# Recurrent block with gated FFN on eight cores: the down projection of tiles 2 to 8 as seven block products, four places for the first tile's weight sums

**Profile.** One profiled execution on the slowest core, in us unless ns is written; L12 is line 12 of the kernel. 1 busy time (PEld: TensorE's weight loads), 2 busy tenths in 40 slices (PEclk: granted clock), 3 DMA queues, 4 the chain that ended last, 5 costly groups with the idle time before them and its releaser, 6 DMA issues.

```text
span 1203.9 us, 22728 instructions; the slowest of 8 cores (1198.5 to 1203.9 us)
## 1 busy us (share of the span) xinstructions
PE 1167.9 (97%) x7760; PEld 757.7 (63%) x7760; DVE 607.7 (50%) x857; ACT 347.5 (29%) x661; POOL 622.2 (52%) x560
## 2 busy tenths in 40 slices
PE   3789999999999999999999999999999999999998
PEld 2335444886458854688447874488645885468843
DVE  3292842666246652666416664266624665266620
ACT  3134132331323331333313323233133333133301
POOL 2062237564546627466284653656454662746624
PEclk9989999999999999999999999999999999999999
DMA  8978761985248842588317872198524983238601
GB/s 273 239 284 210 246 169 58 268 258 176 54 134 255 258 111 67 173 263 257 80 53 232 258 230 53 55 275 259 166 54 135 257 262 106 64 119 247 196 12 59
DMA packets 80880, 208.34 MB, mean 173 GB/s; under 512 B 35712, under 2 KB 35712, under 8 KB 78208
## 3 DMA queue, kind: packets, MB, share of 16 engines
q1 hardware_dynamic: 68448, 154.69, 44.9%
q0 software_dynamic: 9728, 42.73, 11.4%
q10 hardware_dynamic: 2592, 9.48, 2.0%
HBM read 177.78 MB, written 26.21 MB: 169 GB/s over the span
## 4 chain that ended last, share of the span: by engine, by line
PE 94%; DMA 3%; DVE 1%; issue 1%; ACT 0%; DVEq 0%; SPq 0%; ACTq 0%
PE pb L297 42%; PE pb L358 28%; PE pb L250 10%; PE pb L338 9%; PE pb L277 5%; DMA sums<-wbuf 2%; DMA xbuf<-xe 1%; DVE hbT L614 0%; DVE u L627 0%; DVE pu L624 0%; ACT xnb L404 0%; DVE guT L569 0%; ACT xnbT L412 0%; PE pb L224 0%; DVE xbuf L717 0%
## 5 line engine op out<-in xcount | busy, mean ns | idle before, releaser
L358 PE MATMUL pb<-wdfull,hbT 128*128 128x512 bf16 x1536 | 332.8, 379 | 0.0
L297 PE MATMUL pb<-tsum,wbuf 128*128 128x256 f16 x2688 | 320.9, 273 | 0.0
L297 PEld LDWEIGHTS pb<-tsum,wbuf 128*128 128x128 f16 x2688 | 262.4, 98 | 31.4
L358 PEld LDWEIGHTS pb<-wdfull,hbT 128*128 128x128 bf16 x1536 | 150.3, 98 | 181.2
L297 PE MATMUL pb<-xnbT,wbuf 128*128 128x256 f16 x2016 | 248.9, 273 | 1.1 <-DVE u L627 0.4
L297 PEld LDWEIGHTS pb<-xnbT,wbuf 128*128 128x128 f16 x2016 | 196.6, 98 | 27.4 <-issue 3.2
L802 POOL TENSOR_TENSOR wbuf<-wbuf 128x1024 f16<-128x1024 f16 x84 | 178.4, 2124 | 32.7 <-DMA wbuf<-wgu_t 28.4
L569 DVE TENSOR_TENSOR_SCAN guT<-lam_sb,carry,guT 128x512 bf16<-128x512 f32 x64 | 88.0, 1388 | 181.5 <-ACT guT L423 180.8
L810 POOL TENSOR_TENSOR hbT<-c,silu 128x256 bf16<-128x256 f32 x84 | 56.3, 670 | 210.1 <-ACT silu L448 208.7
L828 POOL TENSOR_TENSOR c<-c,s_sb 128x512 bf16<-128x512 bf16 x64 | 77.4, 1209 | 160.8 <-ACT c L484 155.2
L448 ACT ACTIVATE silu<-c 128x256 bf16<-128x256 f32 x252 | 104.4, 414 | 128.0 <-DVE c L642 82.7
(11 more groups left out here) (69 smaller groups left out, 853.9 us busy)
## 6 DMA issues: line engine op xcount, KB each, us to landing
wbuf<-sums SPq DMA_DIRECT2D x84, 768.0 KB, 5.7
wbuf<-wgu_t SPq DMA_DIRECT2D x84, 512.0 KB, 5.4
wbuf<-wgu_t SPq DMA_DIRECT2D x84, 256.0 KB, 5.8
out<-xbuf POOLq DMA_DIRECT2D x31, 512.0 KB, 3.0
xbuf<-xe POOLq DMA_DIRECT2D x7, 2048.0 KB, 9.7
wdfull<-wgu_t SPq DMA_DIRECT2D x12, 1024.0 KB, 19.7
sums<-wbuf ACTq DMA_DIRECT2D x12, 768.0 KB, 8.6
wdfull<-wd_t POOLq DMA_DIRECT2D x6, 1024.0 KB, 11.4
```

The costliest lines, as they stand in the source:

```text
L297: ins = eng.matmul(bank[:, half * 256:half * 256 + 256], w[:, half * 512 + kc * 128:half * 512 + kc * 128 + 128], rhs(kc), start=(first an ...
L358: ins = eng.matmul(pb[b][:, 0:512], hbT[:, c * T + m * 128:c * T + m * 128 + 128], wdfull[:, c * D + n * 512:c * D + n * 512 + 512], start ...
```

**Timings so far.**

| what | value |
|---|---|
| time, median of 3 runs (lowest, highest) | 1209.02 us (1206.14, 1211.57) |
| the profiled execution: its time, its span | 1205.44 us, 1203.9 us |
| TensorE busy | 1167.9 us, 97% of the span |
| VectorE busy | 607.7 us, 50% |
| ScalarE busy | 347.5 us, 29% |
| GpSimd busy | 622.2 us, 52% |
| share of the chain of waits: TensorE, DMA | 94%, 3% |
| share of the chain: groups (L297), down (L358) | 42%, 28% |
| GpSimd, one combine of a block: product, sum (L828, L830) | 1209 ns, 1254 ns |
| GpSimd, one residual sum (L781) | 2167 ns |

**Reference program.**

```python
xn = layernorm(x)
u = xn @ W_in.T + b_in
h[t] = exp(lambda_log) * h[t-1] + gamma * u[t]        # scan over the rows
s = h @ W_out.T + b_out + xn
gate = xn @ (w_gate / 127).T
up = xn @ (w_up / 127).T
g = silu((silu(gate) * up) @ (w_down / 127).T)
out = x + s * g
```

**Modification.** In tiles 2 to 8 the down projection becomes seven products of 2x2 blocks: the hidden activations are split in token and hidden halves, the weights in hidden and output halves, and each product runs for two token halves of 128 rows with 12 steps of 512 columns. Four sums of weight blocks (T1 to T4) are formed once, in tiles 1 and 2, in place in `wdfull`; three plain weight blocks (W21, W11, W22) are loaded from HBM in every tile into the weight buffers of the groups. VectorE forms four sums of the activations per tile and adds the products up; ScalarE copies one pair of banks. The hidden activations and the down weights become float16, with a factor of 2^-14 put into the evictions of the groups. The first tile's weight sums get four places instead of two, three instead of six loads are issued at the start, and the load of `winT` is issued two groups later. GpSimd's residual sums come before the combines, the token sums between the additions.

```diff
-        def down(k, b):
...
+        def down(k):
...
+            for m in range(2):
+                product(m, 2, a22, stay(T4), True)
+            eng.wait_ge(s_b[0], 16 * (k - 1))
+            for m in range(2):
+                product(m, 4, a11, stream(0), True)
+            eng.wait_ge(s_hs, n_hs(k, 2))
+            for m in range(2):
+                product(m, 6, s2, stay(T2), True)
+            eng.wait_ge(s_b[1], 16 * (k - 1))
+            for m in range(2):
+                eng.wait_ge(s_cp, n_cp(k, m))
+                product(m, 4, a12, stream(1), False)
+            eng.wait_ge(s_hs, n_hs(k, 3))
+            for m in range(2):
+                eng.wait_ge(s_e, n_e(k, E_U2 + m))
+                product(m, 6, s3, stay(T3), True)
+            eng.wait_ge(s_sev, n_s(k, 7))
+            for m in range(2):
+                product(m, 0, s1, stay(T1), True)
+            eng.wait_ge(s_b[2], 16 * (k - 1))
+            for m in range(2):
+                eng.wait_ge(s_e, n_e(k, E_C22A + m))
+                product(m, 0, s4, stream(2), False)
```

The new functions of VectorE:

```diff
+        def first_down():
+            eng.wait_ge(s_down, 4)
+            for i in range(3, 6):
+                eng.wait_ge(s_wd[i], 16)
+            weight_tokens(T1, W12, W11, ALU.subtract, 0, 12)
+            weight_tokens(T4, W21, W22, ALU.subtract, 0, 12)
+            eng.drain()
+            weight_tokens(T4, T4, T1, ALU.add, 0, 12)
+        def late_weights(i):
...
+            weight_tokens(T3, W22, W12, ALU.subtract, 2 * i, 2)
+            eng.drain()
+            weight_tokens(T2, W22, T1, ALU.subtract, 2 * i, 2)
+        def h_sum(k, i):
+            if i == 1:
+                eng.wait_ge(s_l, n_l(end(k), L_H21))
+                eng.wait_ge(s_p, last_p(end(k)))
+                eng.drain()
+                eng.tensor_add(hs1, h4[:, 0, 1], h4[:, 1, 1]).then_inc(s_hs, 1)
+            elif i == 2:
+                eng.drain()
+                eng.tensor_sub(hs2, hs1, h4[:, 0, 0]).then_inc(s_hs, 1)
+            elif i == 3:
+                eng.tensor_sub(h4[:, 0, 1], h4[:, 0, 0], h4[:, 0, 1]).then_inc(s_hs, 1)
+        def down(k):
+            def add(dst, bank, u, w=slice(0, 512)):
+                eng.tensor_add(dst[:, w], pb[bank][:, w], u[:, w]).then_inc(s_e, 1)
+            h_sum(k, 3)
+            for m in range(2):
+                eng.wait_ge(s_cp, n_cp(k, m))
+                eng.wait_ge(s_down, n_q(k, Q6, m))
+                add(pu[m], 6 + m, pu[m])
+            eng.wait_ge(s_down, n_q(k, Q2, 1))
+            eng.drain()
+            eng.tensor_sub(h4[:, 1, 0], h4[:, 1, 0], hs2).then_inc(s_e, 1)
+            eng.drain()
+            for m in range(2):
+                eng.wait_ge(s_down, n_q(k, Q7, m))
+                add(u3[m], 6 + m, pu[m])
+                eng.drain()
+                if m == 1:
+                    eng.wait_ge(s_dsilu, n_b(k, 4))
+                add(cdn, 2 + m, u3[m])
+                if k < NT:
+                    token_sum(k + 1, m)
+            for m in range(2):
+                eng.wait_ge(s_down, n_q(k, Q5, m))
+                add(u3[m], m, u3[m])
+                if k < NT:
+                    token_sum(k + 1, 2 + m)
+            for m in range(2):
+                eng.wait_ge(s_down, n_q(k, Q3, m))
...
+                    add(pu[m], m, pu[m])
```

The first tile's places and loads, the streams, and GpSimd's order:

```diff
+LEAD = 3
...
-            if g >= 2:
-                eng.wait_ge(s_st[G % 2], 16 * (g // 2))
+            if g >= 4:
+                eng.wait_ge(s_st[g % 4], 16 * (g // 4))
...
+        def stream_down(k):
+            eng.wait_ge(s_p, last_p(end(k) - 1))
+            eng.dma_start(bpiece(1), wd_t[:, W21 * 6144:W21 * 6144 + 6144]).then_inc(s_b[1], 16)
+            eng.wait_ge(s_p, last_p(end(k)))
+            eng.dma_start(bpiece(0), wd_t[:, W11 * 6144:W11 * 6144 + 6144]).then_inc(s_b[0], 16)
+            if k < NT:
+                for j in range(4):
+                    transpose(k + 1, j)
+            eng.wait_ge(s_down, n_q(k, Q1, 1))
+            eng.dma_start(bpiece(2), wd_t[:, W22 * 6144:W22 * 6144 + 6144]).then_inc(s_b[2], 16)
...
-        for g in range(NFIRST):
+        for g in range(LEAD):
             load_first(g)
...
-            if g == 1:
+            if g == 3:
                 eng.dma_start(winT[:, :], win_t[:, :]).then_inc(s_win, 16)
...
+            elif k < NT:
+                for j in range(4):
+                    residual(k + 1, j)
```

More of the change, by code:

```diff
@@ L3 @@
 import numpy as np
-import ml_dtypes
 import concourse.bass as bass
@@ L25 @@
 NSETUP = 16 * 4
-BORD = (2, 3, 0, 1, 4, 5, 6, 7)
+HSC = 2.0 ** -14
+BORD = (2, 4, 6, 0, 3, 5, 7, 1)
+BORDW = (0, 2, 4, 6, 5, 7, 1, 3)
 G_WTR = 7
@@ L53 @@
 NFIRST = 6
+LEAD = 3
 P1, P6, P5, P7, P2, P3, P4 = range(1, 8)
 G1, U1, G2, U2 = range(1, 5)
+W11, W21, W12, W22 = range(4)
+T1, T4, T3, T2 = range(4)
+NTW = 3 + 12
+Q4, Q1, Q6, Q2, Q7, Q5, Q3 = range(7)
+E_U2, E_S4, E_U3A, E_C21A, E_U3B, E_C21B, E_C22A, E_C22B, E_C12A, E_C12B = 1, 3, 4, 5, 6, 7, 8, 9, 10, 11
 D_U2, D_U4, D_C22, D_H11, D_C12, D_C21 = range(1, 7)
@@ L122, in build_nc @@
     dummy_sb = sb("dummy_sb", [128, 1], F32)
+    h4 = hbT[:, :].rearrange("p (i c j t) -> p i j c t", i=2, j=2, t=256)
+    hs1 = guT[:, :].bitcast(F16)[:, 0:12 * 256].rearrange("p (c t) -> p c t", t=256)
+    hs2 = tsum[:, 0:12 * 256].rearrange("p (c t) -> p c t", t=256)
+    u3 = (u4, c21)
+    cdn = silu[:, :].bitcast(F32)
     xw = xbuf[0]
@@ L144, in build_nc @@
     s_wb = [sem("s_wb_even"), sem("s_wb_odd")]
-    s_st = [sem("s_st_even"), sem("s_st_odd")]
+    s_st = [sem(f"s_st{i}") for i in range(4)]
     s_p, s_d, s_a, s_l = sem("s_p"), sem("s_d"), sem("s_a"), sem("s_l")
@@ L180, in slot, with new_sums, wblk, bpiece @@
         return wbuf[G % 2][:, i * SLOT:(i + n) * SLOT]
+    def new_sums(g, i, n=1):
+        c = 3 * (g // 2 % 2) + i - S2
+        return wbuf[g % 2][:, c * SLOT:(c + n) * SLOT]
     def first(g, i, n=1):
         c = 4 * (g % NFIRST)
-        return wdfull[:, c * D:(c + 4) * D].bitcast(F16)[:, i * SLOT:(i + n) * SLOT]
+        return wdfull[:, c * D + i * SLOT:c * D + (i + n) * SLOT]
     n_s = lambda k, b: 8 * (k - 1) + b + 1
     n_r = lambda k, m: 4 * (k - 1) + m + 1
-    n_b = lambda k, b: 8 * (k - 1) + BORD.index(b) + 1
+    bord = lambda k: BORD if k == 1 else BORDW
+    n_b = lambda k, b: 8 * (k - 1) + bord(k).index(b) + 1
+    n_q = lambda k, i, m: 8 + 14 * (k - 2) + 2 * i + m + 1
+    last_down = lambda k: 8 + 14 * (k - 1)
+    n_e = lambda k, i: 11 * (k - 2) + i
+    n_cp = lambda k, m: 2 * (k - 2) + m + 1
+    n_hs = lambda k, i: 3 * (k - 2) + i
     n_carry = lambda k: k + 1
+    def wblk(i, c, n=1):
+        return wdfull[:, (i * 12 + c) * 512:(i * 12 + c + n) * 512]
+    def bpiece(i):
+        return wbuf[0 if i == 1 else 1][:, 0:12 * 512]
     def width(k):
@@ L269, in plain_group @@
                                                 (F_A21, F_A22, 0), (F_A21, F_A22, 1))):
+                if g == G_WTR and i == 2:
+                    eng.wait_ge(s_tev_a, n_tev(0, 0))
+                    eng.wait_ge(s_tev_v, n_tev(0, 0))
                 if g == G_WIN and i == 2:
@@ L360, in down, with product @@
                     hbT[:, c * T + m * 128:c * T + m * 128 + 128],
-                    wdfull[:, c * D + n * 512:c * D + n * 512 + 512],
+                    wblk(2 * n + c // 12, c % 12),
                     start=(c == 0), stop=(c == NHC - 1))
             ins.then_inc(s_down, 1)
+        def down(k):
+            a11 = lambda c, m: h4[:, 0, 0, c, m * 128:(m + 1) * 128]
+            a12 = lambda c, m: h4[:, 1, 0, c, m * 128:(m + 1) * 128]
+            a22 = lambda c, m: h4[:, 1, 1, c, m * 128:(m + 1) * 128]
+            s1 = lambda c, m: hs1[:, c, m * 128:(m + 1) * 128]
+            s2 = lambda c, m: hs2[:, c, m * 128:(m + 1) * 128]
+            s3 = lambda c, m: h4[:, 0, 1, c, m * 128:(m + 1) * 128]
+            s4 = a12
+            stream = lambda i: lambda c: bpiece(i)[:, c * 512:(c + 1) * 512]
+            stay = lambda i: lambda c: wblk(i, c)
+            def product(m, bank, a, b, first):
+                for c in range(12):
+                    ins = eng.matmul(pb[bank + m][:, 0:512], a(c, m), b(c),
+                                     start=(first and c == 0), stop=(c == 11),
+                                     skip_group_check=True)
+                ins.then_inc(s_down, 1)
+            eng.wait_ge(s_d, last_d(end(k)))
+            eng.wait_ge(s_l, n_l(end(k), L_H21))
+            eng.wait_ge(s_tw, NTW)
+            for m in range(2):
[21 more added lines that the diff above has]
+                product(m, 0, s4, stream(2), False)
         eng.wait_ge(s_id, 16)
@@ L380, in tensor_prog @@
             project_out(k)
+            if k >= 2:
+                down(k)
+                continue
             for b in BORD:
-                down(k, b)
+                plain_down(b)
     def scalar_prog(eng):
@@ L468, in group, with down_copy @@
                 eng.wait_ge(s_l, n_l(G - 1, L_H21))
-            gate(512, c21)
-        def down_silu(k, b):
```

(146 more changed lines are left out.)

99 lines of the change are left out of this document (55 added, 44 removed).

**Estimate beforehand.** TensorE was taken to bound the kernel, its stages following without gaps. 1209 - 36.3 (fewer products) + 14 (TensorE waiting) + 2 (tile 2 and tail) - 7 (first tile) = 1181.7, stated as 1181 us, range 1166 to 1198.

**Outcome.** The kernel now needs 3.5% more time.

The changed kernel took 1256.61 us (median of 5 runs, 1245.58 to 1288.47) against 1207.68 us of the kernel before in the same sessions: ratio 1.0353, 95% interval 1.0306 to 1.0399. It is slower. The profiled execution took 1245.58 us; the span of its slowest core, core 3, is 1244.0 us, 40.1 us over the profiled one of before.

A forecast was written before the change was run, and what follows sets the result against it.

The forecast's parts named there:

- 24 products fewer per tile, 5.2 us, 36.3 us over seven tiles: Down stage on TensorE: 168 products of 0.216 us instead of 192, saving 5.2 us per tile, 36.3 us over seven tiles.
- 2 us of TensorE waiting per tile within the down stage, 14 us in all: Down stage: VectorE's slow fourth activation sum delays additions the last product waits for; 2 us per tile, 14 us in all.
- The strongest way to the other side: Down stage: all four sums slow (32 us), VectorE needs 49 us, 7.5 over today's; about 1254 us; slower given 0.06.
- Streamed weights charged with nothing: Weight blocks streamed while DMA is least loaded, with two products or more to land; no time charged.
- 7 us saved in the first tile: First tile: four places take off the store of sums behind waits of 8.2 and 3.2 us; 7 of 11.4 us counted.
- 1 us for the late weight sums in tile 2: Tile 2: weight sums coming late may cost 1 us.
- 1 us for the longer tail: End of the last tile: its longer tail may cost 1 us.
- What it adds lies on VectorE: Down stage: added work is VectorE's, four sums at 2.1 to 7.9 us each and ten PSUM additions, 6.9 us, per tile.

**Why the prediction was wrong.**

The forecast was 1181 us, range 1166 to 1198; measured were 1256.6 us, with a ratio to the kernel before of 1.0353.

**The main cause of the outcome is that GpSimd itself issues the four output transfers of a tile, and in the new order all four fall among and behind its last four combines** (a combine multiplies a block by `s`, drains, and adds it to `x`). Its drain behind an issue lasted until that transfer had landed, 3.0 to 7.5 us after the issue. So the sum behind the drain came 1.4 to 3.3 us late, and 4.9 to 5.9 us behind the first transfer of a tile, and the last combine ended over 20 us behind the down stage. Group 0, the first products of the next tile, needs its fourth weight sum, which stood behind that combine, and TensorE waited 7 to 8 us a tile. With those transfers issued by SyncE, behind the loads for the next tile's group 1, and the order of GpSimd's and VectorE's work kept, the kernel took 1206.0 instead of 1256.6 us (ratio to the kernel before 0.9935 instead of 1.0353), the last combine ended 13 us behind the down stage, and TensorE's wait for that sum fell from 49.7 to 2.0 us in all.

Point by point:

- *24 products fewer per tile, 5.2 us, 36.3 us over seven tiles.* Right: a down stage went from 41.44 to 36.30 us.
- *2 us of TensorE waiting per tile within the down stage, 14 us in all.* Wrong, and on the careful side: there was none. Three of the four sums of 3,072 elements took 1.75 us and the slow one 2.92, where 2.1 to 7.9 had been allowed. The strongest way to the other side, VectorE at 49 us a stage, did not happen either: it was busy 21.0 us of a stage's 36.3. That this way was priced at 1254 us, near the measured time, is chance.
- *Streamed weights charged with nothing.* Right as far as a run can tell: with the three streamed blocks replaced by resident ones, TensorE still waited 42.5 us for the fourth sum, and the fastest core took 1229.6 us against 1227.2. What they cost once that wait is gone was not measured.
- *7 us saved in the first tile.* Right: its down stage began at 150.4 instead of 157.9 us. The four places, the fewer loads at the start and the later `winT` came together; which of them gave it no run shows.
- *1 us for the late weight sums in tile 2.* Too small: from the down stage of tile 1 to that of tile 2 went 155.1 us instead of 142.7. TensorE waits 9.5 us there, of which 4.4 us for VectorE's sum u4, behind a drain of 1.96 us after its weight sums, and 2.6 us for GpSimd's fourth sum. This comes from the trace alone; no run took it apart.
- *1 us for the longer tail.* Too small: the end behind the last down stage's start took 4.0 us more, although that stage was 5.1 us shorter. With the outputs issued by SyncE it took 43.3 us, 3.0 us less than before.

The step that failed is the sentence "What it adds lies on VectorE": it put the cost of the new order of GpSimd's work at nothing. The added work was followed only to the last product of the down stage, and GpSimd appeared only as an engine that waits for the transposes early in it. But the seven products deliver six of the eight blocks in the last three products, the residual sums stand in front, the outputs and the fourth sum behind, and the next tile's group 0 is as much bound to GpSimd's end as to TensorE's. The six tiles from the down stage of tile 2 to that of tile 8 show the size: 31.2 us more than before, where 19 us less was forecast (six times 5.2 less 2).

Part of the loss is a second-order effect of the wait. After TensorE had stood still for 7 to 8 us the granted clock was at the lower of its two levels for a while (0.85 to 0.90 on the average of 33 to 35 us, in two tiles), and eight products of 256 columns took 1.87 instead of 1.04 us. Over the kernel the products of the groups took 587.4 us against 569.8 before, 17.6 us; with the outputs issued by SyncE 576.6.

Other explanations were tried. Placing the fourth sum ahead of the last combines only renamed the wait: 38.0 us for c22, VectorE's third sum in group 0, which waits for the last combine. Taking VectorE's scans out of the way left the wait at 51.7 us. Issuing the outputs after the combines, still from GpSimd, took the wait away (3.0 us left on its fastest core) but no time: 26.0 us of waiting for u4, the sum before c22, 13.7 us for loads and 9.3 us for a hidden block came in its place. The transfers then ran among the groups' loads; that this is the reason was not tested.

What is left against the forecast: with the outputs by SyncE and the residual sums moved as well the kernel took 1199.1 us. The six tiles then need 140.5 us each, near the 139.5 that the forecast amounts to; the rest lies mostly in tile 2 (159.3 us from the down stage of tile 1 to that of tile 2, where 143.7 was forecast). That the first output of a tile lands late because 1.5 MB for the next tile's group 1 are loaded at that moment is read from the trace: in all six tiles it landed 6.5 to 7.5 us after its issue, and in the last tile, where no next group is loaded, after 3.0 us. It was not tested by itself.

**What to carry to other kernels.**

Where a change shortens a stage on the bottleneck engine, follow every other engine's work past the end of that stage, up to the first instruction of the next stage that waits for it: reordering results can bunch their consumers at the end. GpSimd, where it both computes and issues transfers, paid for an issue in its next drain, which lasted until the transfer had landed; give plain transfers to an engine that has nothing else to do at that moment, or put work that needs no drain behind the issue, as the kernel before did with its residual sums. When one wait is removed, look at the next one and at the bytes you moved before counting the gain.

**What the runs showed of the hardware.**

- A drain on GpSimd lasts until the output transfer that GpSimd issued before it has landed: it ended 0.08 us behind the landing at all 24 places of the changed kernel's trace, while a product between issue and drain ran at once (0.02 us behind the issue). The landing came 3.0 to 3.1 us after the issue with no other transfer in flight (last tile) and 6.5 to 7.5 us after it with a 1.5 MB load in flight, and the sum behind the drain was late by as much as was left of that. This was so also while VectorE ran nothing at all (346.64 to 361.58 us in the run with the scans moved into the groups, sum 5.4 us late). The Trainium skill, SBUF — State Buffer, section "Who interferes with whom", names VectorE's hold on the shared port as what starves GpSimd's descriptor writing; that cannot be the cause in that stretch.
- The Trainium skill, DMA: Bandwidth & Descriptors, section "SWDGE vs HWDGE vs iDMA", says that GpSimd's cores compute the descriptors of the transfers that GpSimd issues and that hardware makes those of SyncE. No run here shows the computing itself. What the traces show is in line with it: with SyncE issuing, the idle time before the combines' sums fell from 71.1 to 10.2 us.
- Combines and scans slow each other: with SyncE issuing the outputs, a combine's product took 1.80 us beside the scans and 1.15 alone, and seven scans beside combines and the fourth sum took 13.99 us (2.0 each), where one beside an idle GpSimd took 1.28 in the changed kernel. The Trainium skill, SBUF — State Buffer, section "Who interferes with whom", says that a VectorE instruction with two SBUF inputs contends with a GpSimd instruction that reads SBUF; the trace agrees in kind.
